# The blanks of the last segment's region, asked for 16 groups later in a planned transformer kernel

### Which function is being tuned?

```python
x = x + attn_a(layernorm(x))     # 16 heads, q and k of 8 + 32 features, softmax, Wo
x = x + ffn(layernorm(x))
x = x + attn_b(layernorm(x))     # 16 heads, two softmaxes, attn1 - lam * attn2, W_proj
x = x + ffn(layernorm(x))

def ffn(x):
    gate_scores = softmax(einsum('btd,de->bte', x, Wg) + bg)
    top1_idx = argmax(gate_scores, axis=-1)
    top1_mask = one_hot(top1_idx, 8)
    top1_weight = sum(gate_scores * top1_mask, axis=-1, keepdims=True)
    h = silu(einsum('btd,edh->bteh', x, W1) + b1)
    o = einsum('bteh,ehd->bted', h, W2) + b2
    return sum(o * top1_mask[..., None], axis=2) * top1_weight
```

### Which lines change?

In the job of the planner that asks for the blanks, both the group whose `mput` (the store of its row maxima) must have been planned and the rank rise by 16: from groups 34 to 41 to groups 50 to 57. The stage `blank` itself and all waits at run time are as before; the plan of the order of all engines is computed anew from it.

```diff
     def blanks():
         for i in range(NE):
-            yield from after(("mput", (4 * B + 2 + i,)))
-            yield from do(4 * B + 2 + i, "blank", i)
+            yield from after(("mput", (4 * B + 18 + i,)))
+            yield from do(4 * B + 18 + i, "blank", i)
```

### What does the profiler show before the change?

How to read it: one execution, slowest core, us unless ns; L and a number is a source line. 1 busy time by engine, 2 the same in 40 slices (tenths; PEclk the granted TensorE clock), 3 DMA queues, 4 the chain that set the end, 5 groups by cost and what they waited for, 6 DMA issues and landing times.

```text
span 1553.0 us, 27030 instructions
## 1 busy us (share of the span) xinstructions
PE 1380.2 (89%) x9196; PEld 592.6 (38%) x9196; DVE 1176.7 (76%) x2034; ACT 1078.8 (69%) x1837; POOL 693.6 (45%) x758
## 2 busy tenths in 40 slices
PE   2999999999999999889998899989888999998656
PEld 1333334335554333345542323223233544442246
DVE  3877788777778689666777898998988788879333
ACT  1566766676566667677787787888877888887612
POOL 3413333324413734487875444414334886442023
PEclk8999999999999999898999999999999999999868
DMA  6687576955762327878411120212115645311034
GB/s 189 185 250 225 166 233 192 277 172 153 229 190 66 88 82 217 262 222 255 138 41 56 52 59 23 69 34 68 43 41 190 191 118 151 105 37 32 1 114 153
DMA packets 131006, 208.47 MB, mean 134 GB/s; under 512 B 16611, under 2 KB 96128, under 8 KB 130870
## 3 DMA queue, kind: packets, MB, share of 16 engines
q1 hardware_dynamic: 121560, 192.40, 41.6%
q0 software_dynamic: 6016, 12.71, 2.5%
q10 hardware_dynamic: 3294, 1.64, 0.4%
HBM read 127.33 MB, written 80.77 MB: 134 GB/s over the span
## 4 chain that ended last, share of the span: by engine, by line
PE 61%; DVE 10%; ACT 9%; POOL 6%; DMA 6%; issue 6%; SPq 2%; ACTq 0%; POOLq 0%; DVEq 0%
PE ps L1180 18%; PE ps L1146 11%; PE ps L1167 10%; ACT P L1370 6%; DVE Mb L1494 6%; PE ps L1261 4%; PE ps L1276 4%; PE ps L1114 4%; POOL ROW L1438 3%; PE ps L1188 2%; DMA X<-xs 2%; PE ps L1214 1%; POOL rs L1716 1%; DMA STK<-qka 1%; PE ps L1233 1%
## 5 line engine op out<-in xcount | busy, mean ns | idle before, releaser
L1494 DVE TENSOR_REDUCE Mb<-ps 128x2 f32<-128x1024 f32 (+1 forms) x980 | 933.0, 987 | 192.9 <-PE ps L1146 187.6
L1370 ACT ACTIVATE P<-ps 128x512 f32<-128x512 f32 (+1 forms) x1127 | 800.8, 758 | 188.8 <-PE ps L1167 155.7
L1146 PE MATMUL ps<-STK 32*128 32x512 f16 (+1 forms) x1536 | 410.8, 388 | 44.5 <-DMA STK<-qka 18.5
L1167 PE MATMUL ps<-STK 32*128 32x512 f16 (+1 forms) x1536 | 412.3, 386 | 29.9 <-ACT P L1370 20.3
L1180 PE MATMUL ps<-P,V 128*32 128x512 f32 x3072 | 414.5, 612 | 7.7 <-ACT P L1370 6.4
L1146 PEld LDWEIGHTS ps<-STK 32*128 32x128 f16 (+1 forms) x1536 | 105.2, 94 | 297.5 <-DVE Mb L1494 107.1
L1167 PEld LDWEIGHTS ps<-STK 32*128 32x128 f16 (+1 forms) x1536 | 108.1, 93 | 258.2 <-ACT P L1370 86.3
L1761 POOL DMA_INDIRECT xs<-ROW,slot x64 | 63.7, 995 | 151.4 <-DVE slot L1584 136.3
L1180 PEld LDWEIGHTS ps<-P,V 128*32 128x32 f32 x3072 | 60.7, 108 | 122.7 <-issue 102.2
L1261 PE MATMUL ps<-XT,WE 128*128 128x128 f32 x696 | 98.4, 286 | 3.5 <-issue 1.9
L1768 POOL TENSOR_TENSOR TH<-TH,Z 128x512 f32<-128x512 f32 x54 | 68.8, 1275 | 63.8 <-ACT Z L1418 63.5
(11 more groups left out here) (156 smaller groups left out, 1373.3 us busy)
## 6 DMA issues: line engine op xcount, KB each, us to landing
WE<-wx SPq DMA_DIRECT2D x87, 576.0 KB, 4.4
STK<-qka SPq DMA_DIRECT2D x62, 480.0 KB, 6.4
qka<-HL SPq DMA_DIRECT2D x96, 256.0 KB
STK<-qkb SPq DMA_DIRECT2D x64, 256.0 KB, 2.7
xs<-pad SPq DMA_DIRECT2D x8, 1554.0 KB, 10.8
qkb<-HL SPq DMA_DIRECT2D x96, 128.0 KB
X<-xs SPq DMA_DIRECT2D x73, 129.5 KB, 3.2
qka<-HL SPq DMA_DIRECT2D x48, 128.0 KB
```

Source lines behind the costliest of these rows:

```text
L1146: mm = eng.matmul(ps[:, bank + i, :], l_, r_, start=True, stop=True)
L1167: mm = eng.matmul(ps[:, bank + i, :], l_, r_, start=True, stop=True)
L1370: eng.activation(P[:, st % 3, j:j + n, :], ps[:, bank:bank + n, :], ACT.Exp, scale=SCALE_A if g < 4 * B else SCALE_B).then_inc(sem("exp"), 1)
L1494: eng.tensor_reduce(Mb[:, g % 2, at:at + 4 * n - 3:4], ps[:, bank:bank + n, :], AX, ALU.max).then_inc(sem("mx"), 1)
```

### How long did it take before?

| | |
|---|---|
| time, median of 3 | 1560.08 us (1557.11 to 1563.54) |
| the profiled execution's own time | 1554.73 us |
| its span | 1553.0 us |
| TensorE matmul busy | 1380.2 us, 89% of the span |
| VectorE busy | 1176.7 us, 76% |
| ScalarE busy | 1078.8 us, 69% |
| GpSimd busy | 693.6 us, 45% |
| mean granted TensorE clock | 0.965 |
| moved by DMA | 208.47 MB |

### What happened to the run time?

The edit saved 0.77% of the run time.

The changed kernel takes 1550.86 us, median of 10 runs (1543.63 to 1553.54), against 1560.43 us of the kernel before, measured beside it (10 runs, 1554.57 to 1563.54): 9.6 us less, a ratio of 0.9923 with a 95% interval of 0.9896 to 0.9950. Measured once more on another occasion it took 1552.99 us against 1563.87 us, ratio 0.9933 (0.9906 to 0.9960).

What follows compares the result with a forecast made beforehand. TensorE was taken as the bound to the end, starved from 580 to 740 us: 9.95 us regained plus 1 to 4 for clock, less 2 for queueing, net about -11 from 1560.08, so 1549 us, range 1540 to 1560.

Steps and rivals of the forecast that it cites:

- The main cause: 580 to 740 us: TensorE is the bound but starves; loads of rows queue behind eight blanks, costing it 10.0 us.
- the twin stretch of segment 2: 1160 to 1320 us, like mixture without blanks: TensorE busy 151.52 us at clock 0.99, against 141.57 at 0.93.
- The first term: 580 to 740 us: the stretch gains 9.95 us of TensorE time, what separates it from segment 2's.
- the second: 580 to 740 us: an estimated 1 to 4 us more gained for the higher clock.
- The order of all engines is planned anew and may leave engines idle at a batch's end: Far from the blanks, a shifted greedy choice: about 1569 us; slower by over 0.5% given 0.08.
- Take off 2 us for transfers that queue behind the late blanks: Behind groups 50 to 57, estimated 840 to 945 us: stacks and row maxima queue behind blanks, 2 us lost.
- A part may stay, because the fills and the weights may still hold the first rows back: Start of segment 1: fills and the burst of weight loads remain; then only 4 to 6 us come.
- The blocks' loads of rows queue behind the blanks: 580 to 740 us: expert blocks' row loads stand behind blanks; TensorE alone waits 10.0 us for them.

Runs made afterwards that it cites:

- the first four experiments: Old plan, all eight blanks late: 0.9913; new plan, blanks early: 0.9959; old plan, three blanks late: 0.9971; old plan, blanks early from ScalarE's queue: 0.9948.

### Why was the prediction right?

The prediction was 1549 us, 11 us faster; measured were 9.6 us and, on the second occasion, 10.9 us.

*The main cause.* The eight blanks, 1.6 MB each, ran through the DMA engines during the expert blocks of segment 1, when these were busy 0.80 of the time, and held up the loads of rows that TensorE needed at once. With the old order of the four compute engines kept and only the blanks moved, the kernel took 1548.89 us against 1562.26 us (ratio 0.9913, 0.9883 to 0.9944), and the twelve groups of attention around that stage (32 to 44) went from 208.9 to 190.0 us. In the changed kernel the same groups took 200.4 us, the median landing of those loads fell from 5.0 to 2.9 us, and TensorE's 10.0 us of waiting for them vanished. That part was forecast as it came. What is not settled is how much of the changed kernel's whole gain is the blanks and how much the new order that came with them (below).

*TensorE is busy 9.95 us less here than in the twin stretch of segment 2, which has no blanks, so that comes back, and 1 to 4 us more for the higher clock.* The first term was right, the second too small. With the old order kept the stage gave back 18.9 us: 10.6 us of idle time, near the 9.95, and 8.3 us of clock, since the same 1313 matmuls were busy 186.81 us before and 178.54 us without the blanks. Busy time in a window counts a slow matmul as busy and hides this part; the time between landmarks shows it.

*The order of all engines is planned anew and may leave engines idle at a batch's end.* The sum put nothing for it; it was named only as the way to a slower kernel. It did cost, in two places. In the stage itself the new order took 200.4 and 201.8 us in two profiles, against 190.0 us in the old order, all without blanks there: about 10 us. And it left TensorE idle late in the kernel, which is the kind of loss that was named: in all three profiles of the new order, 2.5 us of waiting for GpSimd and a fall of the clock made groups 88 to 95 take 93.4 to 95.1 us, against 89.0 before. So the changed kernel kept 8.5 us in the stage in one pair of profiles and 7.1 us in the other, and the number came out right because a clock term that was too small and a cost of the order that was left out offset each other. That was luck.

The whole times still do not make the new order the poorer one. With the blanks left early it was faster than the old one: 1556.26 us, ratio 0.9959 (0.9933 to 0.9985). The two gains don't add: moving the blanks alone gave 0.87%, the new order alone 0.41%, both together 0.77% and 0.67% in two measurements. So within the new order moving the blanks brought only some 0.3%, 4 to 6 us, which the times barely tell from nothing; its profiles show 8 to 9 us of it in the stage (209.5 against 200.4 and 201.8 us). Where the new order helps while the blanks lie early is open.

*Take off 2 us for transfers that queue behind the late blanks.* Nothing was lost in the changed kernel: groups 52 to 57 took 54.5 and 54.4 us with the blanks among them and 54.2 us in the same order with the blanks early. It was luck of the place: the load of x, on which a batch's layer norm waits, was issued 11 us behind one blank and ahead of the next. With the blanks late in the old order, a blank stood 0.5 us ahead of that load, and VectorE stood still for 3.9 us, TensorE for 3.75 us, and the clock then stayed at half for some 17 us: 9.8 us in all in the profiled run. With that one blank moved away the 9.8 us were gone from the place.

*A part may stay, because the fills and the weights may still hold the first rows back.* It did not: from 620 to 640 us the DMA share was still 0.86, but no matmul from 580 to 740 us waited for rows.

*The blocks' loads of rows queue behind the blanks.* This is open. With the blanks issued at about the same moments from ScalarE's queue the kernel was faster as well, 1553.07 us, ratio 0.9948 (0.9923 to 0.9974), so standing in the same queue may be part of the price. The Trainium skill, page "DMA: Bandwidth & Descriptors", section "Queues, rings and completion order", says that each DMA engine takes packets in turn from the queues that have work; by that a load of rows need not wait for a whole blank in another queue. The times agree, but the one profile of that run doesn't show it: the DMA share stayed at 0.81, the median landing of the loads of rows was 4.4 us against 5.0 before and 2.9 with the blanks away, and the stage took only 1.8 of the 18.9 us less.

### What carries over to other kernels?

A bulk transfer that nobody needs for hundreds of microseconds belongs where the DMA engines are idle, and it has to be placed by what stands right behind it in its queue, not by the stage alone: one load caught behind it cost 9.8 us at its place in one profile, half of the 18.9 us that the move had brought. Price such a transfer by the progress of the work (time between the same landmarks), not by an engine's busy time in a window, which hides a slower clock: 8.3 of the 18.9 us here. And where a planner computes the whole order from one constant, pin its result and move the one stage by hand before believing in what the constant did.

### What did the runs show of the hardware?

A gap of TensorE of 3.75 us was followed by a stretch of some 17 us at the lower of the two clock levels, although TensorE was busy 4.75 and 5.00 of 5 us from 890 to 900 us. Two stretches of 24 and 27 us at that level came in another run, and one of 27 us in the run with the blanks in ScalarE's queue, from about 967 us, where no blank was near. In these three TensorE was busy 93 or 94% of the time. Such stretches are likely most of the scatter between runs of one kernel: with all blanks late and none ahead of the load of x, the fastest of six runs took 1539.46 us at a mean granted clock of 0.971 and the slowest 1558.18 us at 0.955, 19 us apart with the same instructions. Over the 30 runs of the kernel before that were measured beside the first four experiments, 0.01 of mean clock went with about 12 us (an estimate, the slope through these runs). What makes the clock fall and stay there is not shown; of that variant only one run was profiled, of 1557.12 us.
